# A two-layer transformer with routed experts: order of first-pass slices and maxima, block size of the second expert stage, bf16 tail pieces in the first, and the engine that reads out Q

### What does this kernel compute?

```python
x = layernorm(x + attn0(x))        # one head of width 1024
x = layernorm(x + ffn0(x))         # 8 experts 1024-4096-1024, the best 2 per row
x = layernorm(x + attn1(x))        # 16 heads of 64, causal
x = layernorm(x + ffn1(x))         # 8 experts 1024-1024-1024, the best 1 per row

def ffn0(x):
    p, i = top_k(softmax(router(x) + 0.1 * lang(x)), 2); p = p / p.sum(-1)
    y = gelu(x @ w1[e] + b1[e]) @ w2[e] + b2[e]
    return (p * y[i]).sum()
def attn1(x):
    q, k, v = split(x @ W_attn + b_attn, 3)
    att = softmax(where(causal, q @ k.T / 8, -inf))
    return (att @ v) @ W_proj + b_proj
def ffn1(x):
    probs = softmax(x @ Wg + bg); e = argmax(probs)
    return probs[e] * (gelu(x @ W1[e] + b1[e]) @ W2[e] + b2[e])
```

### What does the change do?

There are four edits. In the second attention, a step of TensorE issues one first-pass slice ahead of the second-pass scores and the rest behind them; VectorE takes the step's maxima before the normalization, and the transpose of a head's maxima stands at position 8 of the next head's slices, not 5. The second expert stage takes 15 blocks of 256 rows with the code of the first stage, where it had 23 blocks of 128; its second weight matrix comes in two pieces of 1 MB, not one of 2 MB, and row, bias and output buffers and PSUM accumulators are no longer rotated beyond what the first stage has. In the first expert stage, pieces 6 and 7 of the second weight matrix are read from a bf16 copy, which eight added conversions write during the first attention. ScalarE reads Q out of PSUM, where VectorE did.

```diff
 FF = {
-    "f0": dict(HC=32, CPP=4, CP2=4, NP=8, NB=23, K=2, W1=0, W2=32768, T=256, ST=2, XB=1, BB=1),
-    "f1": dict(HC=8, CPP=4, CP2=8, NP=2, NB=23, K=1, W1=40960, W2=49152, T=128, ST=1, XB=3, BB=2),
+    "f0": dict(HC=32, CPP=4, NP=8, NB=23, K=2, W1=0, W2=32768),
+    "f1": dict(HC=8, CPP=4, NP=2, NB=15, K=1, W1=40960, W2=49152),
 }
...
-        if _k == 5 and _h > 0:
+        if _k == 8 and _h > 0:
             P1.append(("fin", _h - 1, 0))
...
 def pe_ffn(m, E, f):
...
-            if n >= NH:
-                E.wait_ge(s[f + "_ge"], n - NH + 1)
+            if n >= 2:
+                E.wait_ge(s[f + "_ge"], n - 1)
...
-            if hc == (HC // 2 if f == "f0" else 1) and b + 1 < NB:
+            if hc == HC // 2 and b + 1 < NB:
                 pe_xtr(m, E, f, b + 1)
...
-            nb = 1 if f == "f0" else 2
-            if hc == 0 and b >= nb:
-                E.wait_ge(s[f + "_yv"], 2 * ST * (b - nb + 1))
-            for st in range(ST):
+            if hc == 0 and b >= 1:
+                E.wait_ge(s[f + "_yv"], 4 * b)
+            for st in range(2):
...
 def pe_attn1(m, E):
...
         if sx < len(STEPS):
+            if n < p1_upto(sx):
+                pe_p1(m, E, n)
+                n += 1
             pe_p2(m, E, sx)
             while n < p1_upto(sx):
                 pe_p1(m, E, n)
...
 def dve_attn1(m, E, own):
     n = P1_V
     for sx in range(len(STEPS) + 2):
-        if sx - 2 in LASTSTEP:
-            dve_norm1(m, E, LASTSTEP.index(sx - 2))
         if sx < len(STEPS):
             while n < p1_upto(sx):
                 dve_p1(m, E, own, n)
                 n += 1
+        if sx - 2 in LASTSTEP:
+            dve_norm1(m, E, LASTSTEP.index(sx - 2))
...
 def dve_comb0(m, E, own):
 
-    E.wait_ge(m.s["dv0"], 1)
-    for t in range(4):
+    for t in range(NT):
         dve_comb0_tile(m, E, own, t)
-    for nt in range(4):
-        for j in range(4):
-            if nt < 3:
-                dve_comb0_tile(m, E, own, 4 * nt + 4 + j)
-            for c in ((), (0, 1), (2, 3, 4), (5, 6, 7))[j]:
-                dve_q(m, E, nt, c)
...
 def act_qkv(m, E, ao):
...
-            for k in range(4 * j, 4 * j + 4 if j < 2 else 0):
-                E.wait_ge(s["k_mm"], 8 * nt + k + 1)
-                E.activation(m.k2(k, nt * 512, 512), m.bank(4 + k % 4), AF.Identity, bias=m.ba[:, 8 + k: 9 + k],
-                             scale=1.0).then_inc(s["k_ev"], 1)
+            for c in range(4 * (j % 2), 4 * (j % 2) + 4):
+                if j < 2:
+                    E.wait_ge(s["k_mm"], 8 * nt + c + 1)
+                    E.activation(m.k2(c, nt * 512, 512), m.bank(4 + c % 4), AF.Identity, bias=m.ba[:, 8 + c: 9 + c],
+                                 scale=1.0).then_inc(s["k_ev"], 1)
+                else:
+                    E.wait_ge(s["q_mm"], 8 * nt + c + 1)
+                    E.activation(m.q2(c, nt * 512, 512), m.bank(4 + c % 4), AF.Identity, bias=m.baq[:, c:c + 1],
+                                 scale=0.125).then_inc(s["q_ev"], 1)
...
+def pool_convert0(m, E, d, e):
+
+    r = (e * 8 + 6) * 128
+    E.dma_start(d["w2t"][e * 256:(e + 1) * 256, :], d["f0_w2"][r:r + 256, :]).then_inc(m.s["dr"], 16)
...
 def pool_ffn0(m, E, d):
...
+    E.wait_ge(s["dr"], 16 * 24)
+    for k in range(2):
+        pool_w(m, E, f, "w2", NP - 2 + k, d["w2t"], m.WT0[:, k:k + 1], boundt)
...
+        for k in range(2):
+            E.wait_ge(s["f0_y"], h0 + (NP - 1 + k) * CPP)
+            pool_w(m, E, f, "w2", NP - 2 + k, d["w2t"], m.WT[:, 2 * b + k: 2 * b + k + 1], boundt)
...
 def pool_ffn1(m, E, d):
...
     for b in range(1, NB):
-        if b + 1 < NB:
-            if b >= 2:
-                E.wait_ge(s["f1_tr"], b - 1)
-            pool_xg(m, E, d, f, b + 1)
-        if b >= 2:
-            E.wait_ge(s["f1_yv"], 2 * (b - 1))
-        pool_b2(m, E, d, f, b)
         for k in range(2):
             E.wait_ge(s["f1_h"], (b - 1) * HC + 4 * (k + 1))
-            pool_w(m, E, d, f, "w1", k, m.WI[:, 2 * b + k: 2 * b + k + 1], bound1)
+            pool_w(m, E, f, "w1", k, d["w1c"], m.WI[:, 2 * b + k: 2 * b + k + 1], bound)
+        E.wait_ge(s["f1_y"], (b - 1) * HC + 4)
+        pool_w(m, E, f, "w2", 0, d["w2c"], m.WI[:, 2 * b: 2 * b + 1], bound)
+        if b + 1 < NB:
+            E.wait_ge(s["f1_tr"], 2 * b + 2)
+            pool_xg(m, E, d, f, b + 1)
         E.wait_ge(s["f1_y"], b * HC)
-        pool_w(m, E, d, f, "w2", 0, m.WI2[:, b:b + 1], bound2)
+        pool_w(m, E, f, "w2", 1, d["w2c"], m.WI[:, 2 * b + 1: 2 * b + 2], bound)
+        E.wait_ge(s["f1_yv"], 4 * b)
+        pool_b2(m, E, d, f, b)
...
 def pool_program(m, E, d):
...
         pool_scatter(m, E, d, "g0_", t, 2)
+        if t < 8:
+            pool_convert0(m, E, d, t)
```

More of the change, by code:

```diff
@@ L59 @@
     + [f + n for f in ("f0_", "f1_")
-       for n in ("xg0", "tr", "xc", "h", "ge", "y", "yv", "ys0", "ys1", "bs", "b20", "cs", "cx")]
-    + ["f0_ct", "f0_ctc", "yg0", "yg1", "yg2", "yg3", "f1_xg1", "f1_xg2", "f1_b21"]
+       for n in ("xg", "tr", "xc", "h", "ge", "y", "yv", "ys0", "ys1", "bs", "b2", "cs", "cx")]
+    + ["f0_ct", "f0_ctc", "yg0", "yg1", "yg2", "yg3"]
     + ["f0_w1_%d" % i for i in range(8)] + ["f0_w2_%d" % i for i in range(8)]
-    + ["f1_w1_%d" % i for i in range(2)] + ["f1_w2_0"]
+    + ["f1_w1_%d" % i for i in range(2)] + ["f1_w2_%d" % i for i in range(2)]
     + ["wl_q", "wl_k", "wl_vp", "q_mm", "q_ev", "k_mm", "k_ev", "v_mm", "v_ev", "vone"]
@@ L191, in xg, with xgT, hT, y @@
         return self.U[:, i * D:(i + 1) * D]
[L193 to L207, removed]
+    def xgT(self):
+        return self.U[:, 2048:4096].rearrange("p (dc s) -> p dc s", dc=DC)
+    def hT(self, hc):
+        return self.U[:, 4096 + hc * 256: 4096 + (hc + 1) * 256]
+    def y(self, st):
+        return self.Uf(12288 + st * 2048, D)
+    def b2(self):
+        return self.Uf(16384, D)
     def b1(self, b, hc, n=1):
@@ L214, in oneh, with acc1, acc2 @@
         return self.mB[:, 8 * b: 8 * b + 8]
[L216 to L222, removed]
+    def acc1(self, n):
+        return self.bank(2 + n % 2, 256)
+    def acc2(self, st, hf):
+        return self.bank(4 + 2 * st + hf)
     def yb(self, slot, par):
@@ L862, in dve_meta @@
     own.step(E.reduce_sum(sk, v3(A, NB), axis=AX.X))
-    own.inc(E.scalar_tensor_tensor(sk, sk, -1.0 * T, rows, ALU.mult, ALU.add))
+    own.inc(E.scalar_tensor_tensor(sk, sk, -256.0, c[:, C_ROW:C_ROW + NB], ALU.mult, ALU.add))
     own.step(E.tensor_tensor(v3(A, NB), v3(B, NB), bc(last, NB), ALU.mult))
@@ L867, in dve_meta @@
     own.step(E.scalar_tensor_tensor(nb, eb, 2048.0, sk, ALU.mult, ALU.add))
-    for st in range(p["ST"]):
+    for st in range(2):
         own.inc(E.scalar_tensor_tensor(m.XI[:, st * 23: st * 23 + NB], nb, 128.0 * st, lv, ALU.add, ALU.min))
@@ L880, in dve_meta @@
                              c[:, C_PIECE:C_PIECE + NP].unsqueeze(1).broadcast_to([128, NB, NP]), ALU.add))
[L881 to L885, removed]
+    if f == "f0":
+        own.inc(E.scalar_tensor_tensor(lv, eb, 256.0, nb, ALU.mult, ALU.add))
+        own.step(E.tensor_scalar(m.m1[:, 48:49], eb[:, 0:1], 256.0, None, ALU.mult))
+        own.inc(E.tensor_tensor(m.WT[:, :].rearrange("p (b k) -> p b k", b=NB), bl(lv, NB, 2),
+                                c[:, C_PIECE:C_PIECE + 2].unsqueeze(1).broadcast_to([128, NB, 2]), ALU.add))
+        own.inc(E.tensor_tensor(m.WT0[:, :], m.m1[:, 48:49].broadcast_to([128, 2]), c[:, C_PIECE:C_PIECE + 2], ALU.add))
+    own.inc(E.scalar_tensor_tensor(corr, start, 256.0, c[:, C_EBASE:C_EBASE + 8], ALU.mult, ALU.subtract))
+    E.tensor_copy(m.m1[:, 49:50], m.m1[:, 0:1]).then_inc(s[gk + "meta"], 1)
     own.wait()
@@ L950, in dve_xgT @@
     s = m.s
[L951 to L954, removed]
+    for st in range(2):
+        E.wait_ge(s[f + "_tr"], 2 * b + st + 1)
+        E.tensor_copy(m.xgT()[:, :, st * 128:(st + 1) * 128],
                       m.bankb(st).rearrange("p (dc s) -> p dc s", dc=DC)).then_inc(s[f + "_xc"], 1)
@@ L980, in dve_ffn @@
             dve_xgT(m, E, f, b + 1)
-        E.wait_ge(s["%s_b2%d" % (f, b % BB)], 16 * (b // BB + 1))
+        E.wait_ge(s[f + "_b2"], 16 * (b + 1))
         E.wait_ge(s[f + "_y"], (b + 1) * HC)
[L983 to L987, removed]
+        for st in range(2):
+            if b > 0:
+                E.wait_ge(s["%s_ys%d" % (f, st)], 16 * b)
             for hf in range(2):
-                E.tensor_tensor(m.y(i)[:, hf * 512:(hf + 1) * 512], m.acc2(f, b, st, hf),
-                                m.b2(f, b)[:, hf * 512:(hf + 1) * 512], ALU.add).then_inc(s[f + "_yv"], 1)
+                E.tensor_tensor(m.y(st)[:, hf * 512:(hf + 1) * 512], m.acc2(st, hf),
+                                m.b2()[:, hf * 512:(hf + 1) * 512], ALU.add).then_inc(s[f + "_yv"], 1)
 def dve_comb0_tile(m, E, own, t):
@@ L1332, in pool_xg, with pool_w @@
 def pool_xg(m, E, d, f, b):
-    p = FF[f]
-    for st in range(p["ST"]):
+    for st in range(2):
         c = st * 23 + b
```

(70 more changed lines are left out.)

77 lines of the change are left out of this document (33 added, 44 removed).

### What did one profiled run look like?

The page is one execution under the profiler, slowest core; times in us unless marked ns, Lnnn a source line. Parts: engine busy times, 40 slices in busy tenths (PEclk is TensorE's granted clock), DMA queues, the critical chain, the costliest instruction groups (busy, mean ns, idle before and its releaser), DMA issues.

```text
span 3274.0 us, 50672 instructions; the slowest of 8 cores (3201.8 to 3274.0 us)
## 1 busy us (share of the span) xinstructions
PE 2705.2 (83%) x17672; PEld 1538.7 (47%) x17672; DVE 998.7 (31%) x2260; ACT 1098.2 (34%) x2070; POOL 716.1 (22%) x752
## 2 busy tenths in 40 slices
PE   6999984999999999999999848877787777566670
PEld 2444443565665666666666523333333333243450
DVE  1225552000000000010000045357777763711115
ACT  1113432132221322323222133236666665421124
POOL 3000113332323333333333031200000000133232
PEclk9999996999999999999999968999999999878795
DMA  9961256295876993989911273236454531157646
GB/s 150 342 153 50 66 112 121 48 172 106 144 140 125 179 186 84 208 146 180 206 55 27 47 202 94 55 63 104 77 91 91 98 52 59 46 154 235 184 152 212
DMA packets 126191, 410.43 MB, mean 125 GB/s; under 512 B 54184, under 2 KB 54200, under 8 KB 103424
## 3 DMA queue, kind: packets, MB, share of 16 engines
q0 software_dynamic: 103392, 337.24, 50.1%
q1 hardware_dynamic: 22560, 69.97, 6.4%
HBM read 1080.13 MB, written 128.45 MB: 369 GB/s over the span
## 4 chain that ended last, share of the span: by engine, by line
PE 70%; DVE 9%; issue 7%; ACT 5%; DMA 5%; another core or an unknown queue 2%; POOL 1%; DVEq 0%; ACTq 0%; POOLq 0%; SPq 0%
PE PS_A L524 22%; PE PS_T L540 11%; PE PS_V L540 11%; DVE OH L1034 4%; PE PS_A L448 3%; PE PS_A L619 3%; DMA W<-w2c_d,WI 2%; PE PS_V L657 2%; PE PS_T L582 2%; PE PS_V L472 2%; PE PS_A L388 2%; PE PS_A L408 2%; PE PS_V L484 2%; ACT W L1254 1%
## 5 line engine op out<-in xcount | busy, mean ns | idle before, releaser
L524 PE MATMUL PS_A<-U,W 128*128 128x256 bf16 (+1 forms) x7360 | 760.2, 265 | 94.1 <-ACT U L1201 57.7
L1201 ACT ACTIVATE U<-PS_A,b1s 128x256 bf16<-128x256 f32 (+1 forms) x920 | 411.0, 453 | 1213.1 <-PE PS_A L524 1149.9
L524 PEld LDWEIGHTS PS_A<-U,W 128*128 128x128 bf16 x7360 | 624.7, 99 | 234.2 <-issue 111.0
L1349 POOL DMA_INDIRECT W<-l_w,WI x360 | 356.5, 990 | 829.4 <-PE PS_V L540 416.5
L540 PE MATMUL PS_T<-W,U 128*128 128x512 bf16 x1664 | 497.7, 389 | 32.5 <-DMA W<-l_w,WI 16.4
L540 PE MATMUL PS_V<-W,U 128*128 128x512 bf16 x1648 | 492.4, 388 | 19.0 <-DMA W<-w2c_d,WI 19.0
L1034 DVE TENSOR_REDUCE OH<-PS_A 128x1 f32<-128x512 f32 (+3 forms) x640 | 365.4, 606 | 114.3 <-PE PS_A L619 66.6
L954 DVE COPY U<-PS_A 128x1024 bf16<-128x1024 bf16 x69 | 45.6, 688 | 1090.1 <-PE PS_A L503 1054.0
L619 PE MATMUL PS_A<-W,X 128*128 128x512 bf16 (+3 forms) x640 | 206.7, 348 | 103.1 <-DVE OH L1034 98.9
L540 PEld LDWEIGHTS PS_T<-W,U 128*128 128x128 bf16 x1664 | 163.6, 100 | 225.5 <-issue 54.0
L540 PEld LDWEIGHTS PS_V<-W,U 128*128 128x128 bf16 x1648 | 163.6, 100 | 215.9 <-issue 32.1
(11 more groups left out here) (254 smaller groups left out, 2737.3 us busy)
## 6 DMA issues: line engine op xcount, KB each, us to landing
yg_d<-U SPq DMA_DIRECT2D x69, 512.0 KB
xs_d<-W POOLq DMA_DIRECT2D x16, 2048.0 KB, 80.5
w1c_d<-l_w POOLq DMA_DIRECT2D x8, 2048.0 KB, 17.3
w2c_d<-l_w POOLq DMA_DIRECT2D x8, 2048.0 KB, 17.5
W<-l_w POOLq DMA_DIRECT2D x8, 1024.0 KB
U<-x_in SPq DMA_DIRECT2D x16, 512.0 KB, 4.5
X<-W SPq DMA_DIRECT2D x32, 256.0 KB, 5.0
x_out<-U SPq DMA_DIRECT2D x16, 512.0 KB, 4.8
```

The source lines that it names most:

```text
L524: t = E.matmul(m.acc1(f, n), m.w1(f, k)[:, w0:w0 + 128], m.xgT(f)[:, dc, :], start=(dc == 0), stop=(dc == DC - 1))
L1201: E.activation(m.hT(f, hc), m.acc1(f, n), AF.Gelu, bias=m.b1(b, hc), scale=1.0).then_inc(s[f + "_ge"], 1)
L1349: E.indirect_dma_start(out, None, src, bass.IndirectOffsetOnAxis(ap=idx, axis=0), bounds_check=bound, oob_is_err=False).then_inc(m.s["%s_% ...
```

### What were the times without the change?

| | before |
|---|---|
| median of 3 executions | 3291.38 us |
| profiled execution, own time | 3275.82 us |
| its span (slowest core) | 3274.0 us |
| spans of the 8 cores | 3201.8 to 3274.0 us |
| busy: PE, DVE, ACT, POOL | 83%, 31%, 34%, 22% |
| bytes moved, HBM rate | 410.43 MB, 369 GB/s |

### What happened to the run time?

The edit saved 5.8% of the run time.

The changed kernel took 3094.74 and 3104.93 us, against 3286.57 to 3291.42 us before: a ratio of 0.9418, with a 95% interval of 0.9351 to 0.9485, so about 191 us less. The forecast was 3165 us (3110 to 3220): the direction was right, the gain too small.

What follows compares the result with a forecast made beforehand. TensorE was taken to bound all four places; gains of 50 + 18 + 8 + 50 = 126 us off 3291 gave 3165 us, between 3110 and 3220 us in 8 of 10 cases.

Steps and rivals of the forecast that it cites:

- the K and Q products: QKV stage: 21.9 us lost to tiles with late layer norms; with ScalarE reading out Q, about 18 us comes back.
- the first expert stage: TensorE waits 16.4 us for weights ahead of the second product; bf16 pieces 6 and 7 halve bytes, saving 8 us.
- A higher clock: Whole kernel: fewer pauses could raise the clock and add some 20 to 30 us of gain, outside the sum.
- The attention's term: Second attention: maxima first and one slice ahead remove TensorE's wait, 64.9 us of it for maxima; about 50 us gained.
- a way to the other side: Second attention, within the opposing case: TensorE's wait only moves to ScalarE; with its other parts the kernel ends near 3300 us.
- two causes: Second attention: TensorE waits for VectorE's maxima, VectorE for ScalarE's reciprocal; reordered maxima and slice remove both, about 50 us.
- the eight conversions hide: First attention: the eight added conversions fall into it and should hide.
- The second expert stage: 335 us falls to about 285 us, 50 us less, from shorter idle time before ScalarE-bound products and on weights.
- hardly changes: Second expert stage: TensorE's work stays near 219.7 us busy, since 15 blocks of 256 rows need 225 us.
- The rival: Conversions delay the first stage by tens of us, second stage transfer-bound at 335 us; near 3300 us; chance of slower 0.03.
- Its third part: Second attention: TensorE's wait is not removed but only moves to ScalarE.

### Why was the prediction right in direction and too small?

**Main cause of the outcome.** The largest part is the second attention, 62 of the 165 us that the last expert product came earlier in the median of the cores. It is VectorE's order that carries it: VectorE stood 102.2 us in its normalization, waiting for ScalarE's reciprocal, with maxima undone behind it that TensorE was waiting for (82.5 us, and 17.6 us more ahead of the transposes of the maxima). With only that order put back the attention took 577 us instead of 488 us; with only TensorE's slice order put back it took 491 us. So 89 us lie between VectorE's two orders. The change also moved the transpose of a head's maxima by three slices; what that is worth by itself was not run.

**The steps that failed.** The forecast of 3165 us was 60 to 70 us too high, and 3110 us, its lower end, too high by 5 to 15 us. Every term pointed the right way, and three of the four were sized too small: the K and Q products (18 us forecast, 35.0 us measured), the first expert stage (8 and 20.7 us) and the attention (50 and 62.3 us). A higher clock was kept out of the sum.

**The attention's term.** It was forecast at 50 us, from a wait for maxima of 64.9 us in part of the stage, and measured 62.3 us. TensorE's idle time did fall by 50 us (122 to 72 us): the wait for maxima fell by 80 us (100.1 to 20.6 us), and the wait for Exp rose by 27 us (12.3 to 39.4 us), which the forecast named only as a way to the other side. That the two come to the forecast 50 us is partly luck. The other 12 us are busy time (428.7 to 417.3 us) of some 2320 matmul records at the same clock of 0.99; the forecast had taken busy time as fixed. Added up one by one the records are nearly as long as before (748.5 and 745.1 us); they overlap more, with 94 pauses between them instead of 201. That the fewer pauses are the reason is argued, not shown. The change was credited with two causes, and only one, the normalization, is worth much.

**The K and Q products.** They were forecast at 18 us, the visible wait of 21.9 us for late layer norms less a little, and measured 35.0 us. This term failed most: it priced the waits and not what TensorE does after each one. The waits went as foreseen (idle time 26.7 to 4.8 us). But the granted clock of the stretch was 0.88 and rose to 0.99, which took 14 us out of the busy time (132.3 to 118.3 us); after one wait of 4.67 us the same 16 products took 6.09 us where they otherwise take 3.62 us, and the six slow sets behind the six waits make 11.5 of the 14 us. With Q put back on VectorE alone the stretch went to 158.0 us, at a clock of 0.88. In the trace of before the slow work follows the waits for a tile (2.2 to 5.1 us): after five of the six the very next eight transposes took 0.97 to 1.01 us and not 0.61 us, behind the wait of 4.67 us at a clock of 0.50; after the sixth, of 2.95 us, they took 0.61 us at a clock of 1.00, and only the products behind them, after a further 1.35 us of waiting, were slow (4.91 us, the first 2.2 us of them at 0.50). The forecast held 20 to 30 us for "a higher clock with fewer pauses" as an extra outside the sum; 14 us of it belonged in this term.

**The first expert stage.** It was forecast at 8 us, half of the 16.4 us wait for weights on the slowest core, and measured 20.7 us in the median of the cores. The core was a fair one: over the eight cores this wait was 7.3 to 34.2 us, 17.4 us in the median. The slip was the half. It was taken from the halved bytes, as if a wait shrank with its transfer, but nearly all of the wait went: 2.4 us are left on the same core, and at most 6.3 us on any. With the f32 pieces put back the stage took 13 to 18 us more. The expectation that the eight conversions hide did not quite hold; with them the gap ahead of the stage was 4 to 6 us longer than its 35 us (in four other kernels that have them 1 to 9 us), so the pieces' net gain is about 10 us.

**The second expert stage.** It was forecast at 50 us and measured 50.3 us, but the agreement is partly luck. On another chip the same two kernels show 32.3 us, because the stage before is 285 us there and not 305 us. The forecast was also counted from a window of 335 us, wider than the stage, which took 322 us on that core; the level that it named, 285 us, was missed by 30 us (254.7 us). The reasons given hold, in another proportion than the prediction lets one think. Requesting the first piece of the second matrix only at the block's end cost 10 to 12 us, and two pieces alone, with 128-row blocks, brought 9 us, on a third chip 15 us. The rest, half or more, comes with the larger blocks: the wait for ScalarE ahead of the first product fell from 42.6 to 0.3 us, and the clock rose from 0.83 to 0.95. The rows give a reason for the first: ScalarE's 473 ns for a chunk leave more room in the 0.95 us of the chunk's products than 367 ns left in 0.55 us. That TensorE's work "hardly changes" was too kind: busy time grew by 16 us on the slowest cores and by 28 us on core 2 of the other chip; idle time fell by 80 and 69 us.

**The sum.** The terms were 50 + 18 + 8 + 50 = 126 us. The stages gave 62 + 35 + 21 + 50 = 168 us, less some 3 us in the gaps: so 42 of about 65 us that the forecast missed are terms sized too small. Of the rest, 5 us come with the slowest core, which ends the kernel (170.6 us between the two profiled spans, where the median of the cores gives 165 us): before, that core's second expert stage took 322 us, 17 us over the median, and after 260 us, 5 us over. The last 20 us stay open: the profiled execution of before took 3275.82 us, 11 to 16 us less than the timed ones, of which no trace was kept, and the profiled one of the changed kernel 3104.93 us, the longer of its two. On the other chip before and after lie some 155 us apart, not 191 us. The lower end of the range, 3110 us, allowed only 55 us beyond the sum.

**The other side.** The rival, conversions holding back the first stage and a transfer-bound second stage, was real in both parts and small: 4 to 6 us, and 41 us of waits for transfers that are left (10.3, 12.0 and 18.7 us) in the second stage, where there were 61 us. Its third part, an attention wait that only moves to ScalarE, came true for 27 of 80 us.

### What carries over to other kernels?

Where an engine runs two interleaved streams, put the work that another engine is waiting for ahead of any instruction that itself waits; that was worth 89 us here. Moving a producer earlier on TensorE brought 2.7 us with that order; without it the attention was slower than before (577 against 550 us), though there a transpose also stood elsewhere. Price a removed TensorE wait with the slower products after it: six sets behind the six waits for a tile lost 11.5 us here, and the granted clock of 0.88 in the windows view shows it. Do not scale a wait with its transfer: with half the bytes of two pieces, a wait of 16.4 us fell to 2.4 us. Take a stage's gain from the median of the cores and from before and after on the same chip: the gain of the second expert stage was 50.3 us in the first pair of profiles and 32.3 us on one other chip.

### What did the runs show of the hardware?

- The same kernel's second expert stage took 305 us on one chip and 285 us on another, in one profile each, while its attention took 550.5 and 550.6 us and its K and Q products 157.4 and 157.0 us.
- In the second attention's slowest variant (normalization first, slice ahead) TensorE stood 107 times, 135 us in all and never longer than 2.1 us, and its granted clock over the 577 us was 0.96. In the K and Q stretch before it stood ten times, 27 us in all and up to 5.1 us, and the clock over 159 us was 0.88. No run varies the length of the waits alone.
- In the first expert stage the stretch from the first product to the first one with the second weight matrix took 45 to 50 us on one die and 30 to 31 us on the other, in the two profiles of before and the two of the changed kernel, and which die was the slow one changed between runs of the same kernel (cores 4 to 7 in the first profile of the changed kernel, cores 0 to 3 in the later one). No run here tells why.
